# First layer of a two-layer attention kernel: a pair's loads are handed out over two rows

### What does this kernel compute?

```python
def _L0_conv_ref(pair_rep, ln_w, ln_b, wq, wk, wv, wb, wg_w, wg_b, wrep_w, wrep_b):
    ...
    x = (pair_rep - mu) * jax.lax.rsqrt(var + EPS) * ln_w + ln_b
    ...
    g = jax.nn.sigmoid(proj(wg_w) + wg_b.reshape(1, NH, C, 1, 1))
    bias = jnp.einsum('hc,bcij->bhij', wb, x)
    scores = jnp.einsum('bhcij,bhcik->bhijk', q, k) * scale + bias[:, :, None, :, :]
    a = jax.nn.softmax(scores, axis=-1)
    o = g * jnp.einsum('bhijk,bhcik->bhcij', a, v)
    o = o.transpose(0, 2, 1, 3, 4).reshape(B, C * NH, H_Z, W_Z)
    return jnp.einsum('oc,bcij->boij', wrep_w, o) + wrep_b.reshape(1, C_Z, 1, 1)
...
x = x + _L0_conv_ref(_gn(x), ...)
x = x + _L1_conv_ref(_gn(x), ...)
```

### Which lines change?

At odd rows SyncE issued the three loads of a pair ahead of the sums' store, and the pair's store (x1) behind it; at even rows neither. Now the x load stays at the odd row; the w load is issued in the next, even row ahead of its sums' store, and the b load behind that store. The pair's store stays where it was. x has semaphores of its own, so that GpSimd's centering waits for x alone, and the multiplication by w waits for w and b.

```diff
-            def load_pair(p, par):
+            def load_x(p, par):
                 wait(sp, S0["res"], p - 1)
-                sp.dma_start(x_in[:, par], x_p[p]).then_inc(c_loaded[par], 16)
+                sp.dma_start(x_in[:, par], x_p[p]).then_inc(x_loaded[par], 16)
+
+            def load_w(p, par):
                 sp.dma_start(w_in[:, par], w_p[p]).then_inc(c_loaded[par], 16)
+
+            def load_b(p, par):
                 sp.dma_start(b_in[:, par], b_p[p]).then_inc(c_loaded[par], 16)
...
                 if nxt and k % 2 == 1 and not (isinstance(b, int) and b * 2 + k // 2 + 3 >= NP):
-                    load_pair(b * 2 + k // 2 + 3, (k // 2 + 1) % 2)
+                    load_x(b * 2 + k // 2 + 3, (k // 2 + 1) % 2)
+                halves = cur and k % 2 == 0 and not (isinstance(b, int) and b * 2 + k // 2 + 2 >= NP)
+                if halves:
+                    load_w(b * 2 + k // 2 + 2, k // 2)
                 if cur:
                     store_sums(r, k % 2)
+                if halves:
+                    load_b(b * 2 + k // 2 + 2, k // 2)
                 if prv and cur and k % 2 == 1 and not (isinstance(b, int) and b * 2 + k // 2 < 1):
                     store_pair(b * 2 + k // 2 - 1, (k // 2 + 1) % 2)
...
             def center_pair(i, par):
                 p = i * 2 + par
-                pool.wait_ge(c_loaded[par], i * 48 + 48)
+                pool.wait_ge(x_loaded[par], i * 16 + 16)
...
             def split_pair(i, par):
                 p = i * 2 + par
+                pool.wait_ge(c_loaded[par], i * 32 + 32)
                 pool.wait_ge(S0["nstep"], p * 5 + 2)
```

More of the change, by code:

```diff
@@ L222, in two_layers @@
         b_loaded = [[sem(f"b_loaded{par}_{h}") for h in range(2)] for par in range(2)]
+        x_loaded = [sem("x_loaded0"), sem("x_loaded1")]
         c_loaded = [sem("c_loaded0"), sem("c_loaded1")]
@@ L368, in _ @@
             sp.wait_ge(setup_done, SETUP_OPS)
-            load_pair(0, 0)
-            load_pair(1, 1)
+            for p in range(2):
+                load_x(p, p)
+                load_w(p, p)
+                load_b(p, p)
             each_row(sp, H, 4, row0, tail=2)
```

### What did one profiled run look like?

The page is one execution under the profiler, slowest core; times in us unless marked ns, Lnnn a source line. Parts: engine busy times, 40 slices in busy tenths (PEclk is TensorE's granted clock), DMA queues, the critical chain, the costliest instruction groups (busy, mean ns, idle before and its releaser), DMA issues.

```text
span 4620.8 us, 139524 instructions
## 1 busy us (share of the span) xinstructions
PE 4236.2 (92%) x39172; PEld 3126.1 (68%) x39172; DVE 3924.8 (85%) x12527; ACT 3576.1 (77%) x11400; POOL 2479.0 (54%) x2207
## 2 busy tenths in 40 slices
PE   4548999999999999999999979999999999999999
PEld 0005666666666666666666668888888888888887
DVE  7777888888888888888888868888888888888888
ACT  3436777777777777777777768888888888888887
POOL 3006777777777777777777733333333333333333
PEclk7778999999999999999999989999999999999999
DMA  9885666666666666666666634444444444444443
GB/s 338 332 308 165 204 202 206 208 209 202 207 205 202 208 204 208 204 204 209 205 206 202 199 99 105 106 106 108 104 106 106 107 104 106 106 107 105 105 106 93
DMA packets 780178, 787.33 MB, mean 170 GB/s; under 512 B 108272, under 2 KB 607344, under 8 KB 780144
## 3 DMA queue, kind: packets, MB, share of 16 engines
q1 hardware_dynamic: 780144, 786.93, 55.4%
HBM read 443.75 MB, written 208.67 MB: 141 GB/s over the span
## 4 chain that ended last, share of the span: by engine, by line
PE 46%; DVE 21%; issue 16%; ACT 7%; POOL 4%; DMA 3%; SPq 2%; DVEq 1%; ACTq 0%; POOLq 0%
PE ps L760 11%; PE ps L662 9%; DVE prod L1068 7%; DVE ps L1050 6%; PE ps L678 5%; PE ps L622 5%; ACT p_sb L859 4%; PE ps L808 4%; PE ps L796 4%; DVE qk_sb L1110 4%; POOL og_sb L477 3%; PE ps L737 3%; DVE nmax L1050 2%; DVE gr_sb L1076 1%; DMA p_sb<-in_ln_b_dram 1%
## 5 line engine op out<-in xcount | busy, mean ns | idle before, releaser
L1050 DVE CUSTOM_DVE_ANT_0 ps<-ps,nbias 128x256 f32<-128x256 f32 x4096 | 1638.0, 447 | 288.9 <-PE ps L622 219.2
L859 ACT ACTIVATE p_sb<-ps,nmax 128x256 f32<-128x256 f32 x2048 | 952.7, 485 | 309.1 <-DVE nmax L1050 309.0
L848 ACT ACTIVATE p_sb<-ps,nmax 128x256 f32<-128x256 f32 x2048 | 962.2, 481 | 243.7 <-DVE nmax L1050 236.2
L1068 DVE STREAM_TRANSPOSE prod<-p_sb 128x256 f32<-128x256 f32 x1024 | 599.3, 624 | 55.5 <-ACT p_sb L859 50.0
L477 POOL TENSOR_TENSOR og_sb<-gr_sb,prod 128x512 f32<-128x512 f32 x256 | 325.7, 1272 | 546.2 <-DMA prod<-sums_dram 507.1
L662 PE MATMUL ps<-ident_sb,p_sb 128*128 128x128 f32 x4096 | 615.0, 273 | 0.0
L1050 DVE DVE_READ_ACCUMULATOR2_ANT nmax<- 128x1 f32 x4096 | 576.3, 141 | 0.0
L1110 DVE SCALAR_TENSOR_TENSOR qk_sb<-ps,qk_sb 128x512 f16<-128x512 f32 x768 | 506.8, 688 | 16.4 <-ACT qk_sb L891 9.8
L527 POOL TENSOR_TENSOR ya<-ya,mean_r 128x512 f32<-128x512 f32 x128 | 164.4, 1284 | 635.0 <-DMA ya<-x_dram 629.3
L652 PE MATMUL ps<-pT_sb,v_sb 128*64 128x256 f32 x4096 | 499.0, 385 | 4.1 <-DVE x L1143 1.2
L662 PEld LDWEIGHTS ps<-ident_sb,p_sb 128*128 128x128 f32 x4096 | 479.9, 141 | 12.3 <-ACT p_sb L848 0.4
(11 more groups left out here) (144 smaller groups left out, 9338.6 us busy)
## 6 DMA issues: line engine op xcount, KB each, us to landing
turned_dram<-prod SPq DMA_DIRECT2D x512, 256.0 KB, 2.8
pT_sb<-turned_dram SPq DMA_DIRECT2D x512, 256.0 KB, 3.0
stacked<-qk_sb SPq DMA_DIRECT2D x2048, 64.0 KB, 2.0
prod<-sums_dram SPq DMA_DIRECT2D x512, 128.0 KB, 3.0
x_in<-in_x_dram SPq DMA_DIRECT2D x128, 256.0 KB, 3.0
w_in<-in_ln_w_dram SPq DMA_DIRECT2D x128, 256.0 KB, 3.6
b_in<-in_ln_b_dram SPq DMA_DIRECT2D x128, 256.0 KB, 4.4
x_dram<-x SPq DMA_DIRECT2D x128, 256.0 KB, 3.8
```

The costliest lines, as they stand in the source:

```text
L848: nc.scalar.activation(p_sb[:, h % 4, t, :], psS[h % 2][:, t, :], ACT.Exp, bias=nmax[:, par, 2 * h + t:2 * h + t + 1], scale=-1.0, accum_o ...
L859: nc.scalar.activation(p_sb[:, h, t, :], psS0[h][:, t, :], ACT.Exp, bias=nmax[:, par, 2 * h + t:2 * h + t + 1], scale=-1.0, accum_out=rsum ...
L1050: last = v.tensor_tensor_reduce(bank[:, t, :], bank[:, t, :], nbias[:, h, t, :], 1.0, BIG, ALU.add, ALU.min, nmax[:, par, 2 * h + t:2 * h ...
L1068: last = v.transpose(blocks[:, h, :, t, :].rearrange("p (i u) j -> p i u j", u=JT), p_sb[:, h, t, :].rearrange("p (u j i) -> p i u j", u=J ...
```

### How fast was the old version?

| | before |
|---|---|
| device time, median of 3 | 4634.3 us (4630.88 to 4635.26) |
| profiled execution | 4622.98 us, span 4620.8 us |
| PE, DVE, ACT, POOL busy | 92%, 85%, 77%, 54% |
| DMA queue q1 | 786.93 MB, 55.4% of 16 engines' span |
| first layer, 1000 to 1600 us | DVE 517.83 of 600 us, PE 557.32, DMA share 0.64, 205 GB/s |
| chain that ended last | PE 46%, DVE 21%, issue 16%, ACT 7%, POOL 4%, DMA 3% |

### What was expected?

It took the first layer's wait on the sums' DRAM round trip as the bound: 1.0 us of odd wait gone, 0.3 us given back, 0.7 us times 128 pairs, 90 us; 4545 us, range 4480 to 4625, faster 0.79.

### Faster or slower?

The kernel now needs 3.6% less time.

| | before | after |
|---|---|---|
| device time, median | 4634.8 us (4630.9 to 4636.0) | 4468.6 us (4465.1 to 4471.0) |
| ratio to before | | 0.9642, 95% interval 0.9626 to 0.9659 |
| span of the profiled execution | 4620.8 us | 4462.9 us |
| DVE, TensorE busy, 1000 to 1600 us | 517.83, 557.32 us of 600 | 556.86, 593.99 us of 600 |
| rows whose sums were stored, 1000 to 2200 us | 133 | 144 |

The kernel is 166 us faster, 3.6%. The bytes are the same (786.93 MB on the queue). The whole difference lies in the first layer: its GpSimd output products run from 381.8 to 2677.4 us before, from 391.3 to 2519.7 us after, and from the last of them to the end of the span it is 1943 us in both.

A forecast was written before the change was run, and what follows sets the result against it.

The forecast's parts named there:

- where the wait was and that it would go: First layer: VectorE waits 1.18 us in the odd row of each pair; about 1.0 us of it gone.
- nothing but waiting could shrink: Whole kernel: no byte is removed, so only waiting can get shorter.
- 0.3 us given back: Even row, w load ahead of its sums: 0.2 to 0.4 us lost per pair, taken as 0.3 us.
- 0.57 us of slack: Even row: GpSimd ends at 1521.37, TensorE starts the projection at 1521.94, so 0.57 us of delay is covered.
- the term for traffic ahead, 0.6 us: Odd row, sums' store to spread: with only x left ahead, 0.6 us less from traffic.
- The issue term: Odd row on SyncE's queue: sums' store issued up to 1.07 us earlier, less where sums aren't ready yet.
- 1.0 to 1.6 us forecast: Odd row's round trip through DRAM: 1.0 to 1.6 us earlier, from issue and traffic together.
- the ceiling: First layer: VectorE's full wait in the odd rows would be 151 us.
- The way to slower that was named: Delayed even block store delays turned loads: odd row gains only 0.5 us, even pays 1.0 beyond slack; 4698 us; slower 0.14.

### Why was the prediction right in the place and wrong in the size?

The prediction was 4545 us, 4480 to 4625, faster. The measured 4468.6 us lies below the range: 166 us gained where 90 us were forecast, 1.30 us for each of 128 pairs of rows in place of 0.7.

**The main cause of the gain.** Before the change, 512 KB of w and b loads stood in SyncE's queue right ahead of the softmax sums' store of every odd row. The store is a small transfer at the head of a round trip through DRAM on which GpSimd, then TensorE, then VectorE wait. With the loads in place and in order, but cut to an eighth of their bytes, the kernel took 0.9668 of the time before (0.9651 to 0.9684), nearly the 0.9642 of the change; the time from the odd sums' issue to the issue of the spread, the transfer that reads them back, fell from 3.83 to 2.09 us. The change moves the bytes and gets 2.60 us. That it isn't only fewer bytes in all is shown by a kernel that moves every byte, with seven eighths of w and b in the other row and the last eighth as two loads ahead of the odd sums: 2.11 us. (From the moment when the sums are ready the order is another, since these two kernels issue them later: 4.53 us before, 2.77 after the change, 2.4 with w and b cut, 3.4 with the two extra loads.)

**Right: where the wait was and that it would go.** The prediction read from the waits that every second row held VectorE for 1.18 us, and took the odd row's round trip to be the reason. In the waits after, this is 1.1 us in 1200 us in place of 75.6. It also held that nothing but waiting could shrink, since no byte goes: the bytes on the queue are 786.93 MB in both.

**Wrong: "0.3 us given back" by the even row.** This step failed in its sign. The prediction added a w load to the even row's timeline as it stood, and compared the extra 0.8 us with 0.57 us of slack. But that timeline was itself late. SyncE issues in order, and in the odd row it stood at the spread until the sums had landed (209.8 us in 1200 for the rows of both kinds before, 71.2 after); the block store and the turned loads stand behind the spread, and the next, even row's sums behind them. So the even row's sums were issued 1.33 us after they were ready, with no load ahead of them. After the change it is 0.20 us, with a load ahead; with the w and b loads cut to an eighth and left in the odd row, 0.12 us. The even row's trip became 1.34 us shorter (7.86 to 6.52 us). The sign of it stood in the trace before: the issue of the turned loads ends at 1513.33 us and the even sums are issued at 1513.54, but they had been ready at 1512.17. The prediction did not ask when they were ready.

**Wrong: the term for traffic ahead, 0.6 us.** From the sums' store to the spread the prediction read 3.72 us in one odd row and 2.77 us in one even row; it put the 0.95 us between them down to all three loads, and 0.6 us of it to w and b. Measured, the odd row's interval fell by 1.23 us (3.83 to 2.60) with x still ahead. The two rows understated the difference, which is 1.21 us in the means (3.83 and 2.62), and next to nothing of it was left for x. The issue term, "up to 1.07 us", came out at 0.53 us (0.70 to 0.17). Together the odd trip came 1.64 us earlier, just over the top of the 1.0 to 1.6 us forecast; the sum had counted on 1.0.

**Wrong: the ceiling.** "The full wait would be 151 us" took VectorE's wait for the whole prize, and 166 us were gained. TensorE was the busiest engine there, and its wait is longer than VectorE's: 42.68 idle us of 600, which at 33.25 pairs (66.5 pairs in 1200 us) is 1.28 us a pair, 164 us in 128 pairs; in 1200 us 81.7 of the idle 86.7 are the wait for GpSimd's product. After, TensorE is idle for 6.01 of 600 us, 0.17 us a pair, so 1.1 of the 1.3 us gained a pair are this idle time, where the sum had 0.7. The rest lies in its busy time. ScalarE's wait for TensorE's query projection, 91.3 us in 1200, went too. The near match of 164 and 166 us is partly luck, since the ends of matmuls are modelled: in the kernel with two more loads ahead of the odd sums TensorE stood idle hardly longer (6.22 of 600 us), and the time was a point of the ratio higher (0.9742 against 0.9642).

**The way to slower that was named** (the later block store of the even row delays the turned loads, and these the odd sums) didn't show: the odd sums are issued 0.17 us after they are ready. That the even row's slack is limited was right all the same. With two more issues ahead of the odd sums, the slack from GpSimd's end to TensorE's start fell to 0.08 us in the odd and 0.17 us in the even row (0.45 after the change) and the ratio rose to 0.9742 (0.9725 to 0.9758).

**Place or spreading?** Both. With all three loads left in the odd row, w and b behind the sums' store, the ratio was 0.9767 (0.9749 to 0.9784): 65% of the gain. There the spread of the odd row has the loads ahead of it: 4.27 us from its issue to GpSimd's start against 3.89 us. The rest comes with the other row. The separate semaphore for x, with the old order of loads, gave 0.9998 (0.9985 to 1.001): it is worth nothing here.

The traces fit the Trainium skill, DMA: Bandwidth & Descriptors, section "Queues, rings and completion order": on each of the DMA engines descriptors are consumed in ring order, and a semaphore's increment lands only after that engine's earlier writes. Here a store of 16 KB was followed by its dependent transfer after 3.83 us with 768 KB of loads ahead, and after 2.09 us with 320 KB. No run parts that order from mere sharing of the engines among the transfers in flight.

What stays open: how the 1.23 us divide between w, b and the turned transfers around them. No run moved one load alone, and whether w or b is the better one to leave ahead wasn't tried.

### What carries over to other kernels?

In one in-order queue, a small transfer that others wait for should have as few bulk bytes ahead of it as the schedule allows: first move them behind it, then share them out over the steps that have slack. Before charging a step for new work, see how long its inputs had been ready when it was issued: a delay there with nothing ahead is a backlog of the step before, and goes when that does. For the size of a gain, look at the idle time of the busiest engine in that stage too, and not only at the wait at the end of the chain (here 164 and 151 us, and 166 gained); neither is a bound.

### What was not expected of the hardware?

The same loads landed sooner when they were spread out, at a higher total rate (205 before, 222 GB/s after, 1000 to 2200 us). DMA issues of that stretch, KB each, median us from issue to landing, before and after:

```profile
w_in<-in_ln_w_dram SPq DMA_DIRECT2D x66, 256.0 KB, 3.6
b_in<-in_ln_b_dram SPq DMA_DIRECT2D x66, 256.0 KB, 4.4
x_dram<-x SPq DMA_DIRECT2D x66, 256.0 KB, 3.8
```

```profile
w_in<-in_ln_w_dram SPq DMA_DIRECT2D x72, 256.0 KB, 3.0
b_in<-in_ln_b_dram SPq DMA_DIRECT2D x72, 256.0 KB, 3.2
...
x_dram<-x SPq DMA_DIRECT2D x72, 256.0 KB, 2.3
```

Before, in the run of three 256 KB loads each took longer than the one before it (3.0 us for x, 3.6, 4.4), and the pair's store behind them (x_dram) 1.5 us longer than after (3.8 against 2.3). The order alone doesn't do it: with w and b behind the sums' store of the same row, w issued 1.64 us after x in one row where it was 0.45, they landed in 2.7 and 3.0 us and the pair's store in 3.0. The queue's mean load of 0.64 of 16 engines showed none of that, and after the change it was higher, 0.69. Before, it was 0.84 from the x load to the odd row's spread (1503.20 to 1508.50 us) and 0.40 from 1513.50 to 1518.00: a stretch was crowded, not the average.
